# Wider second-layer matmuls in an attention and mixture-of-experts kernel, and partial sums moved between the row maxima

## What was changed

Three things are done at once. In batches 3 to 6 the two sums of weighted contexts of three batches back are made between and after the two row maxima, ahead of the low parts, and `at_position` is made before the batches begin. In the second layer, experts 0 to 6 use `two`: one matmul of 448 columns (high weights x high and low input) and one of 224 (low weights x high input), into a bank for each half of the output; VectorE then multiplies both column blocks by the gate and adds them to `y_t` one after the other. The last expert keeps three matmuls of 224 columns, but its input is scaled by its gate beforehand: VectorE scales the four banks of the hidden layer, ScalarE copies the high part behind its copies of chunks 20 and 21, VectorE subtracts for the low part, and its result is only added. The second pair waits for these parts.

```diff
@@ regions and banks
+        ht_last = Region(at_gated, late.at).take("ht_last", [P, HT, 2, TOK], F32R)
-        Y_BANKS = [[6, 7], [2, 3]]
+        Y_BANKS = [6, 2, 4, 0]
         def y_bank(e, k=0):
-            return A_BANKS[1] if e == E - 1 and k == IT - 1 else Y_BANKS[e // 2 % 2][e % 2]
+            return Y_BANKS[e % 4] + k
@@ ScalarE
+            def last_hidden_high(i):
+                act.wait_ge(last_scaled, i + 1)
+                act.activation(ht_last[:, 2 * i:2 * i + 2, 0, :],
+                               banks[:, A_BANKS[i], 0:2 * TOK].rearrange("p (j t) -> p j t", j=2), ACT.Copy).then_inc(last_high, 1)
                 chunk_high(n)
+                if n in (S * E + 4, S * E + 5):
+                    for i in range(2 * (n - S * E - 4), 2 * (n - S * E - 4) + 2):
+                        last_hidden_high(i)
@@ VectorE
+            dve.wait_ge(ident_set, 1)
+            dve.tensor_reduce(at_position[:], ident[0:ROWS, 0:ROWS].rearrange("p (j t) -> p t j", j=HH), AX_X, ALU.add)\
+                .then_inc(position_set, 1)
...
             for s in range(2, B + 1):
                 if s < B:
                     row_max(s, 0)
+                if s - 1 in LATE_BATCHES:
+                    sums_out(s - 3, 0)
                 if s < B:
                     row_max(s, 1)
+                if s - 1 in LATE_BATCHES:
+                    sums_out(s - 3, 1)
                 if s in LATE_BATCHES:
                     unit_low(late_unit(s, 0))
                     unit_low(late_unit(s, 1))
                 if s + 2 < B:
                     context_high(s + 2)
-                if s == 2:
-                    dve.tensor_reduce(at_position[:], ident[0:ROWS, 0:ROWS].rearrange("p (j t) -> p t j", j=HH), AX_X, ALU.add)\
-                        .then_inc(position_set, 1)
...
-                if s in LATE_BATCHES:
-                    for k in range(IT):
-                        sums_out(s - 2, k)
                 if 0 <= s - 1 < B:
                     probs_low(s - 1)
...
+            def last_hidden_scaled(i):
+                pre = banks[:, A_BANKS[i], 0:2 * TOK].rearrange("p (q t) -> p q t", t=NT)
+                dve.wait_ge(h_mm, ST)
+                dve.wait_ge(ht_low, i + 1)
+                dve.scalar_tensor_tensor(out=pre, in0=pre, scalar=0.0,
+                                         in1=gate_rep[:, E - 1].unsqueeze(1).to_broadcast([P, 2 * B, NT]), op0=ALU.max, op1=ALU.mult)\
+                    .then_inc(last_scaled, 1)
+            def last_hidden_low(i):
+                dve.wait_ge(last_high, i + 1)
+                dve.tensor_tensor(ht_last[:, 2 * i:2 * i + 2, 1, :], banks[:, A_BANKS[i], 0:2 * TOK].rearrange("p (j t) -> p j t", j=2),
+                                  ht_last[:, 2 * i:2 * i + 2, 0, :], ALU.subtract).then_inc(last_low, 1)
...
-            def add_expert(e, tiles=slice(0, IT), wait=None):
...
+            def add_expert(e):
+                dve.wait_ge(y_mm, e + 1)
+                halves = banks[:, y_bank(e):y_bank(e) + IT, 0:2 * TOK]
+                gated = halves.rearrange("p k (ab t) -> p k ab t", t=NT)
+                dve.tensor_tensor(gated, gated, gate_rep[:, e].unsqueeze(1).unsqueeze(1).to_broadcast([P, IT, 2 * B, NT]), ALU.mult)\
+                    .then_inc(y_mult, 1)
+                dve.wait_ge(y_mult, e + 1)
+                dve.wait_ge(y_begun, 1)
+                need(dve, y_done, e)
+                dve.tensor_tensor(y_t[:], halves[:, :, 0:TOK], y_t[:], ALU.add).then_inc(y_half, 1)
+                dve.wait_ge(y_half, e + 1)
+                dve.tensor_tensor(y_t[:], halves[:, :, TOK:2 * TOK], y_t[:], ALU.add).then_inc(y_done, 1)
+            def add_last(k):
+                dve.wait_ge(y_mm, E + k)
+                need(dve, y_done, E - 1)
+                dve.tensor_tensor(y_t[:, k], banks[:, y_bank(E - 1, k), 0:TOK], y_t[:, k], ALU.add).then_inc(y_done, 1)
             for pair in range(PAIRS):
                 n = S * E + PC * (pair + 1)
+                if pair == 0:
+                    for i in range(PC):
+                        last_hidden_scaled(i)
+                    for i in range(2):
+                        last_hidden_low(i)
                 chunk_lows(n - PC + WPARTS - 1, min(n + WPARTS - 1, NCHUNK - 1))
+                if pair == 0:
+                    for i in range(2, PC):
+                        last_hidden_low(i)
                 add_expert(2 * pair)
...
             for k in range(IT):
-                add_expert(E - 1, slice(k, k + 1), E + k)
+                add_last(k)
@@ TensorE, second_layer
+                    if pair == 1:
+                        pe.wait_ge(last_low, PC)
                     if pair >= 2:
                         pe.wait_ge(y_done, e - 3)
...
-                    last = tile_three(pe, banks[:, y_bank(e, k), k * TOK:k * TOK + TOK], lambda a: w_parts[:, slot(n), a, m, at:at + P],
-                                      lambda b: ht_parts[:, 2 * c + m, b], first=c == 0 and m == 0 and (k == 0 or e == E - 1),
-                                      last=c == PC - 1 and m == 1)
+                    if e == E - 1:
+                        last = tile_three(pe, banks[:, y_bank(e, k), 0:TOK], lambda a: w_parts[:, slot(n), a, m, at:at + P],
+                                          lambda b: ht_last[:, 2 * c + m, b], first, final)
+                    else:
+                        last = two(pe, y_bank(e, k), lambda a: w_parts[:, slot(n), a, m, at:at + P], ht_parts[:, 2 * c + m],
+                                   first, final)
```

More of the change, by code:

```diff
@@ L275, in build @@
         h_mm, h_done, ht_high, ht_low = sem("h_mm"), sem("h_done"), sem("ht_high"), sem("ht_low")
+        last_scaled, last_high, last_low = sem("last_scaled"), sem("last_high"), sem("last_low")
+        y_half = sem("y_half")
         y_mm, y_mult, y_done, out_stored = sem("y_mm"), sem("y_mult"), sem("y_done"), sem("out_stored")
@@ L1025, in _ @@
             y_steps = [0]
-            def add_expert(e, tiles=slice(0, IT), wait=None):
[L1029 to L1035, removed]
+            def add_expert(e):
[5 more added lines that the diff above has]
+                dve.wait_ge(y_mult, e + 1)
                 dve.wait_ge(y_begun, 1)
                 need(dve, y_done, e)
-                dve.tensor_tensor(y_t[:, tiles], scaled, y_t[:, tiles], ALU.add).then_inc(y_done, 1)
+                dve.tensor_tensor(y_t[:], halves[:, :, 0:TOK], y_t[:], ALU.add).then_inc(y_half, 1)
[5 more added lines that the diff above has]
+                dve.tensor_tensor(y_t[:, k], banks[:, y_bank(E - 1, k), 0:TOK], y_t[:, k], ALU.add).then_inc(y_done, 1)
             for pair in range(PAIRS):
                 n = S * E + PC * (pair + 1)
+                if pair == 0:
[3 more added lines that the diff above has]
+                        last_hidden_low(i)
                 chunk_lows(n - PC + WPARTS - 1, min(n + WPARTS - 1, NCHUNK - 1))
+                if pair == 0:
+                    for i in range(2, PC):
+                        last_hidden_low(i)
                 add_expert(2 * pair)
@@ L1346, in second_layer @@
                 for m in range(2):
-                    last = tile_three(pe, banks[:, y_bank(e, k), k * TOK:k * TOK + TOK], lambda a: w_parts[:, slot(n), a, m, at:at + P],
-                                      lambda b: ht_parts[:, 2 * c + m, b], first=c == 0 and m == 0 and (k == 0 or e == E - 1),
-                                      last=c == PC - 1 and m == 1)
+                    first, final = c == 0 and m == 0, c == PC - 1 and m == 1
+                    if e == E - 1:
[4 more added lines that the diff above has]
+                                   first, final)
                 if c == PC - 1 and (k == 1 or e == E - 1):
```

## The computation

```python
# x (16,112,256), ctx (16,375,256), 16 heads of 16
x = x + attention(layernorm(x), ctx)            # softmax(q k^T / 4) v, output projection
z = layernorm(x)                                # the second part, tokens transposed
g = mean over the batch of (relu(z gW1^T + gb1) gW2^T + gb2)   # (112, 8): a gate per position and expert
W1 = sum_e g[e] eW1[e];  b1 = g @ eb1           # eW1 (8, 1024, 256)
W2 = sum_e g[e] eW2[e];  b2 = g @ eb2           # eW2 (8, 256, 1024)
y = relu(z W1^T + b1) W2^T + b2                 # per position
out = x + y
```

## Baseline

| | |
|---|---|
| time, median of 3 runs | 196.52 us |
| the profiled execution | 198.2 us, span of its slowest core 196.5 us |
| busy: TensorE, VectorE, ScalarE, GpSimd | 188.3, 124.8, 97.7, 118.4 us |
| granted TensorE clock | 0.997 to 1.000 on all cores |
| second-layer matmuls (224 columns) | 384, 43.0 us |
| context x probabilities (448 and 224 columns) | 90 and 90, 30.8 and 19.3 us |
| 30 weight chunks, 512 KB each | 4.5 us from issue to landing (median) |

### Its profile

The page is one execution under the profiler, slowest core; times in us unless marked ns, Lnnn a source line. Parts: engine busy times, 40 slices in busy tenths (PEclk is TensorE's granted clock), DMA queues, the critical chain, the costliest instruction groups (busy, mean ns, idle before and its releaser), DMA issues.

```text
span 196.5 us, 3830 instructions; the slowest of 8 cores (194.1 to 196.5 us)
## 1 busy us (share of the span) xinstructions
PE 188.3 (96%) x1502; PEld 177.4 (90%) x1502; DVE 124.8 (64%) x232; ACT 97.7 (50%) x181; POOL 118.4 (60%) x76
## 2 busy tenths in 40 slices
PE   6989989999999979999999999999999999999993
PEld 6977778889998879999769999999999999999993
DVE  1776898884996897777645699719013463453623
ACT  2157857764635746768661255744445533344200
POOL 4068396785996997865863189976584443333400
PEclk9999999999999999999999999999999999999999
DMA  5925567868589889940262300773977675662001
GB/s 114 276 84 158 158 152 185 223 137 256 140 207 285 248 191 291 284 176 2 63 173 90 107 0 11 213 210 98 327 214 218 191 216 170 188 208 103 3 0 47
DMA packets 13362, 31.52 MB, mean 160 GB/s; under 512 B 1632, under 2 KB 6688, under 8 KB 13344
## 3 DMA queue, kind: packets, MB, share of 16 engines
q1 hardware_dynamic: 13072, 31.15, 54.9%
q10 hardware_dynamic: 272, 0.13, 0.3%
HBM read 31.04 MB, written 0.23 MB: 159 GB/s over the span
## 4 chain that ended last, share of the span: by engine, by line
PE 70%; DVE 9%; DMA 8%; POOL 6%; ACT 3%; issue 2%; POOLq 0%
PE banks L307 41%; DMA ct_raw<-in_ctx_t 8%; PE banks L1065 7%; PE banks L1131 4%; POOL ct_parts L496 3%; PE banks L292 3%; PE banks L1280 3%; PE banks L1106 2%; DVE ct_parts L777 2%; DVE qt_parts L799 2%; POOL cn_parts L501 2%; DVE ut L794 2%; PE banks L295 2%; PE banks L1160 1%; PE banks L1235 1%
## 5 line engine op out<-in xcount | busy, mean ns | idle before, releaser
L540 POOL TENSOR_TENSOR w_parts<-raw,w_parts 128x1024 fp32r<-128x1024 f32 x20 | 48.7, 2446 | 31.8 <-ACT w_parts L583 27.1
L583 ACT ACTIVATE w_parts<-raw 128x1024 fp32r<-128x1024 f32 x30 | 31.8, 1059 | 31.7 <-PE banks L307 29.0
L307 PE MATMUL banks<-ht_parts,w_parts 128*128 128x224 f32 x384 | 43.0, 274 | 0.0
L307 PEld LDWEIGHTS banks<-ht_parts,w_parts 128*128 128x128 f32 x384 | 43.0, 192 | 0.0
L496 POOL TENSOR_TENSOR ct_parts<-ct_raw,ct_parts 128x752 fp32r<-128x752 f32 x15 | 27.2, 1816 | 21.6 <-DVE ct_parts L777 13.7
L307 PE MATMUL banks<-gated_parts,w_parts 128*128 128x224 f32 x336 | 38.2, 275 | 0.0
L307 PEld LDWEIGHTS banks<-gated_parts,w_parts 128*128 128x128 f32 x336 | 37.8, 192 | 0.1
L1065 PE MATMUL banks<-ct_parts,qt_parts 128*112 128x376 f32 x180 | 34.1, 336 | 0.6 <-DVE qt_parts L799 0.6
L1065 PEld LDWEIGHTS banks<-ct_parts,qt_parts 128*112 128x112 f32 x180 | 30.3, 175 | 1.4 <-DVE qt_parts L799 0.8
L292 PE MATMUL banks<-pt_parts,cn_parts 128*128 128x448 f32 (+1 forms) x90 | 30.8, 389 | 0.0
L501 POOL TENSOR_TENSOR cn_parts<-cn_raw,cn_parts 128x768 fp32r<-128x768 f32 x15 | 28.0, 1865 | 4.2 <-ACT cn_parts L552 4.2
(11 more groups left out here) (123 smaller groups left out, 204.2 us busy)
## 6 DMA issues: line engine op xcount, KB each, us to landing
raw<-in_w SPq DMA_DIRECT2D x30, 512.0 KB, 4.5
cn_raw<-in_ctx_n SPq DMA_DIRECT2D x15, 384.0 KB, 5.4
ct_raw<-in_ctx_t SPq DMA_DIRECT2D x15, 375.0 KB, 6.1
z_raw<-in_w SPq DMA_DIRECT2D x2, 512.0 KB, 8.2
cn_last_raw<-in_ctx_n SPq DMA_DIRECT2D x1, 384.0 KB, 5.5
ct_third_raw<-in_ctx_t SPq DMA_DIRECT2D x1, 375.0 KB, 7.9
wq_raw<-in_wq SPq DMA_DIRECT2D x1, 256.0 KB, 4.4
wk_raw<-in_wkt SPq DMA_DIRECT2D x1, 256.0 KB, 4.7
```

The lines of the kernel that those rows point to most:

```text
L307: mm = pe.matmul(out_ap, left(a), right(b), start=first and n == 0, stop=last and n == len(PASSES) - 1, skip_group_check=True)
L540: pool.tensor_tensor(w_parts[:, slot(n), 1], raw[:, slot(n)], w_parts[:, slot(n), 0], ALU.subtract)\
L583: act.activation(w_parts[:, slot(n), 0], raw[:, slot(n)], ACT.Copy).then_inc(w_high, 1)
```

## Timing with the edit

The kernel now needs 1.4% less time.

The changed kernel takes 194.17 us (median) against 196.84 us for the kernel before beside it; the ratio is 0.9862, with a 95% interval of 0.9835 to 0.9888, so 2.7 us less. The forecast was 194.3 us.

A forecast was written before the change was run, and what follows sets the result against it. TensorE was taken to bound the kernel where the change acts. Wider matmuls -1.8, last gate -0.4, VectorE's charge +0.3 and moved sums -0.3 gave -2.2 us, so 194.3 us, range 193.2 to 195.4.

The forecast's parts named there:

- Wider matmuls: Second layer, experts 0 to 6: 112 products as a 448-column and a 224-column matmul save 0.016 us each, 1.8 us.
- The last gate: End of the kernel: the gate multiply between the last matmul and the last sum goes, saving 0.4 us.
- VectorE's charge: First quarter of the second layer: added scalings and subtractions delay a chunk's low part past TensorE's need, costing 0.3 us.
- The sums between the maxima: Attention: moving sums and `at_position` removes TensorE's 0.64 us wait; context loads may swallow some, so 0.3 us gain counted.
- The rival: Second layer's first quarter: VectorE's order holds TensorE over 2 us, giving 197.2 us; no own chance, slower given 0.04.

## Afterwards

### Why the prediction was right, and where its terms were not

**The main cause of the 2.7 us is one matmul fewer in each of 112 products of the second layer, worth 2.1 us.** The second layer took 43.0 us and takes 40.9 us. With everything of the change kept and only the 448-column matmul cut into two of 224 columns, the layer took 43.05 us and the kernel stood at 0.9966 of the time before, where the changed kernel stands at 0.9862.

- *Wider matmuls: 1.8 us forecast, 2.1 us measured.* The prediction put the gain at 0.016 us per product, with the pace of the pair of 448 and 224 columns taken from the attention (0.320 us). The pair takes 0.317 us here, so the difference to 0.336 us is 0.019 us. The step held; its size was 0.3 us low because the pace was borrowed: of the attention's matmuls a third have 119 rows, and in the trace of before, at 71 us, products of 128 rows took 0.31 us and those of 119 rows 0.32 to 0.33 us.
- *Why it is shorter, which the prediction did not say.* The runs point to the weight loads. Cut into 336 and 112 columns, with as many matmuls and columns as 224 and 224, the product took 0.376 us, the layer 47.6 us and the kernel 201.15 us; a fixed cost of each matmul alone would have left the product at 0.336 us. The weight loads of this layer (128 rows by 128 columns) follow each other no closer than 0.107 to 0.112 us, so a row of matmuls of 224 columns goes at 0.112 us each. In the changed kernel, where every second one has 448 columns, a matmul of 224 columns takes 0.104 us, half of the 0.212 us of the wide one; with a fixed cost in each it would take more than half. The three matmuls of a product were paced by three loads, 3 x 0.112 us; in the pair the columns set the pace, 0.212 + 0.104 us. The Trainium skill's page "TensorE: Matmul & The Clock Gate", section "LDWEIGHTS (loading the stationary operand)", puts a load at the number of columns of the weights over 1.2 in ns, which is 107 ns for 128; the least distances of loads in this layer, 107 to 112 ns, agree. The attention's transposes don't: their loads have 128 columns too, of 112 rows, and follow each other 0.095 us apart, so the 0.11 us holds for products like these and not for every matmul.
- *The last gate: 0.4 us forecast, 0.43 us measured.* With the gate put back outside, a multiply of 0.41 us and 0.02 us of issue stood again between the last matmul and the last sum.
- *VectorE's charge: 0.3 us forecast, nothing measured.* This step failed. The prediction had the low part of chunk 19 (the fourth chunk of the second layer) end 0.3 us after TensorE wanted it; it ended 0.2 us before. Four scalings took 2.22 us, not 2.5, since the recorded operations of one engine overlap a little, and two low parts 1.14 us. Without the scalings the layer was no shorter (41.0 us). The margins are 0.2 and 0.5 us.
- *The sums between the maxima: 0.3 us forecast, and not settled.* The wait of 0.64 us for the low part of the probabilities went, as said. That the batches behind it would keep the gain was wrong: the weighting of the context now waits for the sums, 0.16 to 0.20 us in three batches and 0.40 us in a fourth, and by 46 us core 1 was 0.07 us worse off. Alone the moved sums gave a ratio of 0.9984 (0.9953 to 1.0015), so at most 0.9 us. With them put back into the changed kernel the ratio was 0.9897 (0.9829 to 0.9966), against 0.9862 and 0.9819 in two timings with them moved: 0.7 and 1.5 us, within the intervals. What they may still do lies behind 50 us, where some cores wait for low parts of the probabilities. These waits add up over the eight cores to 2.6 and 2.9 us in the two profiles with the old order (8 of 16 cores) and to between nothing and 1.8 us in the six with the new (11 of 48 cores), and the four times with the sums put back, 194.6 to 196.4 us, all lie above the eleven times of the changed kernel that the ratios count, 193.9 to 194.6 us. Both speak for a gain, but the timings were not made side by side, and where the late waits come from was not tested.

What the traces show outright is 2.1 + 0.4 = 2.5 us. The measured gain is 2.7 us in the first timing and, by the ratio of 0.9819, 3.6 us in the second; the rest is what the sums and the late waits leave open. The forecast gain of 2.2 us was too small: the wider matmuls were counted 0.3 us too low, and a charge of 0.3 us was not due. The time of 194.3 us came out close to 194.17 partly by luck, since the kernel before took 196.84 us beside it and 196.52 us in the runs that the forecast started from.

The rival, that VectorE's new order would hold TensorE for over 2 us in the first quarter, was off by the whole amount: TensorE has no idle entry in the second layer. At the fourth chunk, though, only 0.2 us were to spare.

### What to carry to other kernels

Count the weight loads beside the columns: where matmuls of 224 columns or fewer followed each other here with weights of 128 rows and 128 columns, each held TensorE for 0.11 us on average, and the gain was in joining those that share weights. Don't cut a wide matmul so that a piece is shorter than a load; a cut of 336 and 112 cost 4.6 us more than one of 224 and 224. A reorder on the engine that feeds TensorE must be followed to the next thing that waits for what was moved back: here a sum moved behind a maximum freed its bank 0.16 to 0.4 us late.

### What the runs showed that was not expected

- The same 672 columns with the same weights took 0.317 us as 448 + 224, 0.336 us as 224 + 224 + 224 and 0.376 us as 336 + 112 + 224, so the size of the pieces matters more than their number.
- The granted TensorE clock was 0.997 to 1.000 on all cores in every one of these profiles, so none of the differences is one of the clock.
- From the first scores to the second layer, cores of one execution of one program differed by up to 2.0 us (before: 128.0 to 130.0 us). VectorE waited for loads of context between 30 and 95 us on all of them, for 2.1 to 8.0 us by core; over the eight cores the mean was 6.1 and 6.5 us in the two profiles with the old order of the sums and 2.0 to 4.9 us in the six with the new. Why it fell isn't shown; differences of half a microsecond in the slowest core's time are no more than this spread.
